# Large matmuls of two channels in a row, then the small ones of both

**Trace summary.** The page is one execution under the profiler, slowest core; times in us unless marked ns, Lnnn a source line. Parts: engine busy times, 40 slices in busy tenths (PEclk is TensorE's granted clock), DMA queues, the critical chain, the costliest instruction groups (busy, mean ns, idle before and its releaser), DMA issues. The chain is left out here.

```text
span 1149.1 us, 25891 instructions; the slowest of 8 cores (1128.1 to 1149.1 us)
## 1 busy us (share of the span) xinstructions
PE 968.4 (84%) x7464; PEld 865.1 (75%) x7464; DVE 652.2 (57%) x864; ACT 599.4 (52%) x912; POOL 428.8 (37%) x884
## 2 busy tenths in 40 slices
PE   4587599999288899999999687999999996787776
PEld 4586599998287899999999687999999996222222
DVE  3376576776033677777777243768777874222222
ACT  3265466665132566666666232667666663433333
POOL 0000000000255577776776255657767764000000
PEclk9798799999589899999999798999999998889999
DMA  9996299999877699999999775899999995999998
GB/s 232 255 267 168 86 342 342 341 331 337 244 229 212 164 261 262 273 240 267 269 262 263 220 234 155 226 259 273 266 262 269 272 264 156 304 325 304 315 305 246
DMA packets 130967, 295.88 MB, mean 257 GB/s; under 512 B 24324, under 2 KB 49503, under 8 KB 130816
## 3 DMA queue, kind: packets, MB, share of 16 engines
q1 hardware_dynamic: 123664, 269.26, 82.8%
q10 hardware_dynamic: 7168, 24.97, 7.3%
HBM read 201.17 MB, written 93.00 MB: 256 GB/s over the span
## 5 line engine op out<-in xcount | busy, mean ns | idle before, releaser
L554 PE MATMUL psC<-y_high,mat_high 128*128 128x256 f32 x1152 | 338.5, 294 | 21.8 <-POOL d_top L698 11.0
L554 PE MATMUL psC<-y_low,mat_high 128*128 128x256 f32 x1152 | 322.4, 280 | 0.0
L554 PE MATMUL psC<-y_high,mat_low 128*128 128x256 f32 x1152 | 322.0, 279 | 0.0
L638 DVE TENSOR_TENSOR y_low<-d,y_high 128x1024 fp32r<-128x1024 f32 x192 | 237.3, 1237 | 76.0 <-ACT y_high L598 66.3
L554 PEld LDWEIGHTS psC<-y_high,mat_high 128*128 128x128 f32 x1152 | 219.0, 190 | 25.7 <-issue 25.6
L554 PEld LDWEIGHTS psC<-y_high,mat_low 128*128 128x128 f32 x1152 | 219.9, 191 | 0.0
L554 PEld LDWEIGHTS psC<-y_low,mat_high 128*128 128x128 f32 x1152 | 218.2, 189 | 0.0
L598 ACT CAST y_high<-d 128x1024 fp32r<-128x1024 f32 x192 | 200.6, 1045 | 1.4 <-DMA d<-y_d 0.3
L756 PE MATMUL psD<-g,w_out 96*96 96x512 f32 x268 | 131.1, 639 | 46.8 <-ACT g L737 42.4
L612 ACT ACTIVATE shared<-psC 128x272 f32<-128x272 f32 x192 | 76.6, 399 | 179.7 <-DMA g_d<-shared 136.6
L540 PE MATMUL psC<-feat_high,y_low 128*128 128x192 f32 x432 | 108.3, 293 | 47.7 <-POOL y_low L682 47.5
(11 more groups left out here) (90 smaller groups left out, 1633.7 us busy)
## 6 DMA issues: line engine op xcount, KB each, us to landing
d<-y_d SPq DMA_DIRECT2D x384, 271.8 KB, 5.2
y_d<-y SPq DMA_DIRECT2D x64, 544.0 KB, 5.4
shared<-in_basis SPq DMA_DIRECT2D x108, 256.0 KB, 3.9
g<-g_d SPq DMA_DIRECT2D x33, 768.0 KB, 19.5
g_d<-shared SPq DMA_DIRECT2D x192, 104.0 KB
y_d<-y SPq DMA_DIRECT2D x64, 272.0 KB, 5.1
xp<-in_x_patches SPq DMA_DIRECT2D x17, 768.0 KB, 14.5
xr<-in_x_tiles SPq DMA_DIRECT2D x33, 384.0 KB, 16.6
```

The lines of the kernel that those rows point to most:

```text
L554: pe.matmul(out[:, j * NT:(j + NJ - 1) * NT], mat[mk][:, t // 2 % 2, start:start + 128], parts[yk][:, q % 2 * (NJ - 1) * NT:(q % 2 + 1) * ...
L638: v.tensor_tensor(split(y_low, t % L_RING), own_patches(t), split(y_high, t % H_RING).bitcast(F32), ALU.subtract).then_inc(low_set, 1)
```

**Starting point.**

- median of three runs: 1147.78 us
- the profiled execution's own time: 1150.68 us
- its span (slowest core, 7): 1149.1 us
- spans of the eight cores: 1128.1 to 1149.1 us
- busy: PE / DVE / ACT / POOL: 84% / 57% / 52% / 37%
- 780 to 840 us: PE / DVE / ACT / POOL busy: 59.12 / 46.87 / 41.85 / 46.61 us of 60
- 780 to 840 us: granted clock, DMA share, GB/s: 1.00, 1.01, 268
- loads d<-y_d, issue to landing, whole run: 5.2 us
- stores g_d<-shared, 780 to 800 us, issue to landing: 5.1 us

**Task.**

```python
x = einsum('oc,bchw->bohw', w_in, group_norm(x))       # 96 -> 384 channels, image 256x256, batch 4
xf = rfft2(patches of 8x8) * fft_filt
x = irfft2(xf)                                          # y: one 8x8 spectrum per patch
x12 = depthwise3x3(x, w_dw)
x1, x2 = x12[:, :192], x12[:, 192:]
x = gelu(relu(depthwise3x3(x1, w_dw3))) * relu(depthwise5x5(x2, w_dw5))
out = x_input + einsum('oc,bchw->bohw', w_out, x)
```

**Change tried.** TensorE does the large matmuls of an even channel and of the odd one behind it, and then side and top of both. A new semaphore, tiled, counts channels whose large matmuls are done, and y_high and y_low are released by it and no longer by the side matmuls. ScalarE and VectorE make the high and the low parts of two channels in each even step, ahead of the matrices of the next pair, and none in the odd step. Rings keep their sizes.

```diff
@@ tensor: tiles() returns its last matmul
                 wait(pe, gated, t - O_RING + 1)
-                tiles(t, 1)
-                pe.wait_ge(side_set, t // 2 + 1)
-                side(t, 0)
-                side(t, 1)
-                wait(pe, top_gated, t // TOPS - 1)
-                top(t).then_inc(top_done, 1)
+                tiles(t, 1).then_inc(tiled, 1)
+                for u in (t - 1, t) if t % 2 else ():
+                    pe.wait_ge(side_set, u // 2 + 1)
+                    side(u, 0)
+                    side(u, 1)
+                    wait(pe, top_gated, u // TOPS - 1)
+                    top(u).then_inc(top_done, 1)
@@ scalar
             def high(t):
...
-                wait(act, prod[1], t - H_RING + 1)
+                wait(act, tiled, t - H_RING + 1)
...
-                if t + AHEAD < HID:
-                    high(t + AHEAD)
-                if t % 2 == 0 and (t + 2) % CHUNK:
-                    matrices(t // 2 + 1)
+                if t % 2 == 0:
+                    for u in (t, t + 1):
+                        if u + AHEAD < HID:
+                            high(u + AHEAD)
+                    if (t + 2) % CHUNK:
+                        matrices(t // 2 + 1)
                 gelu(t)
@@ vector
             def low(t):
...
-                wait(v, prod[1], t - L_RING + 1)
+                wait(v, tiled, t - L_RING + 1)
...
-                if t % CHUNK + AHEAD < CHUNK:
-                    low(t + AHEAD)
-                if t % 2 == 0 and (t + 2) % CHUNK:
-                    matrices(t // 2 + 1)
+                if t % 2 == 0:
+                    for u in (t, t + 1):
+                        if u % CHUNK + AHEAD < CHUNK:
+                            low(u + AHEAD)
+                    if (t + 2) % CHUNK:
+                        matrices(t // 2 + 1)
                 gate(t)
```

**Forecast.** TensorE was taken to set the pace, nearly full. Loop plus stores gave 5.6 us a pair against 5.16: (5.6 - 5.16) x 96 = 42 us slower, a little less for DMA room; 1184 us, range 1158 to 1212.

**Outcome.** New time over old: 1.0525, so slower.

The changed kernel took 1209.47 us (median of four runs, 1208.04 to 1209.56), beside 1149.62 us for the kernel before on the same chip. The ratio is 1.0525 (95% interval 1.0497 to 1.0554): 60 us slower, where 1184 us and a range of 1158 to 1212 us were forecast. Medians are over all executions, among them some in which the cores of one half of the chip ran at a lower clock (1200.54 us once for the kernel before); the ratios leave those out, so a ratio need not be the quotient of two medians. The profiled execution's span is 1207.9 us (core 0), that of before 1149.1 us (core 7).

The account below looks back on a forecast made before the run.

Parts of the forecast that it names:

- Slower, by a loop through the ring of y_high: Three-slot y_high: second high waits for the first channel's large matmuls, then serial work, 5.5 us a pair; slower 0.85.
- The hand-overs, four of about 0.1 us: Steps between engines in the y_high loop, estimated at about 0.1 us each, raising 5.14 us to 5.5 us a pair.
- The three operations and the large matmuls: Loop without hand-overs: high 1.05, low 1.23, low matrices 0.66, one channel's large matmuls 2.20 us; 5.14 us together.
- Gelu held up by stores, about 0.1 us a pair: ScalarE: two gelus released at once leave the even channel's store less time in its three-slot ring; about 0.1 us a pair.
- The pair before, 5.16 us: TensorE's time for two channels in the kernel before, taken as 2 x 2.58 us.
- One changeover saved per pair, about 0.1 us: TensorE: small matmuls of two channels together remove one changeover per pair, about 0.1 us, some 10 us over 96 pairs.
- the other side: Hand-overs and lows shorter than counted, chain fits under TensorE's 5.06 us, only changeovers show: about 1138 us; faster 0.09.

**Why the prediction was right, and where it missed.**

The main cause of the 60 us: ScalarE makes the high part of an odd channel for the next pair in a slot that the even channel in flight must first leave, and the low matrices that the next pair needs first were put behind that channel's high and low. Large matmuls (2.38 us to the release), high, low, low matrices and the hand-over to TensorE then run one after the other, in 5.83 us a pair, and TensorE, which took 5.10 us for most pairs before and 5.32 us on average, stands still for the rest. With the matrices made between the two highs and between the two lows, and nothing else changed, the kernel took 1.0158 of the time before in place of 1.0525.

**Slower, by a loop through the ring of y_high: right.** The prediction said that the second high of a step waits until the first channel in flight has left its large matmuls, and that high, low and low matrices follow one after the other before the next pair can start. Three runs bear it out. Making the matrices between the two highs and lows broke the loop at one place. A fourth slot of y_high loosened it at another: the channels then took 16.5 us more than before, not 55, though the whole kernel took 1.0448, as its smaller basis ring slowed the making of matrices. TensorE's old order with the highs and lows in twos left it whole and took 1.0631.

**The hand-overs, four of about 0.1 us: too small.** This is the term that was mis-sized most. The loop was put at 5.5 us and measured 5.83. The three operations and the large matmuls were put at 5.14 us; what the loop takes beyond that came to 0.69 us and not 0.4. The high starts 2.38 us behind the first large matmul and not 2.20 (0.18 us), the low 0.17 us behind the high and the next pair 0.46 us behind the low matrices. Of these 0.81 us 0.12 go off again, as VectorE's two operations took less than counted. Most of it is the last one, 0.46 us from the low matrices to the matmul. TensorE had four waits in a row there, the low matrices first, and worked off the other three afterwards. With the low matrices waited for last the hand-over was 0.15 us and the kernel took 1.0304 of the time before. The Trainium skill, Perfetto Trace Analysis, section Identifying Dependency Chains, says that an instruction which waits on several engines may have separate semaphore instructions ahead of it; the trace agrees that such waits are work of their own, at (0.46 - 0.15) / 3 = 0.10 us each on average.

**Gelu held up by stores, about 0.1 us a pair: not in this kernel.** ScalarE waited for stores 0.4 us in 120, and 39.2 us before the change. The slower loop gives each store more time. The mechanism exists behind the first one: with the matrices in between, gelu waited for stores 26.7 us in 120. The two losses do not add, so this term stood in the sum wrongly.

**The pair before, 5.16 us: a single pair's worth, not the average.** The sum took one channel of 2.58 us, which nothing held up, twice. Over all pairs of that trace the average is 5.32 us. The sum was (5.6 - 5.16) x 96 = 42 us, from which a little was taken off, and the traces give (5.92 - 5.32) x 96 = 58 us. The errors did not all point the same way: the hand-overs were 0.29 us too small, the stores' 0.1 us was not there, the pair before was 0.16 us too short, and the average pair after is 0.09 us longer than the loop of 5.83. That the time, 1209 us, still lay in the range, 3 us below its upper end, owes something to luck.

**One changeover saved per pair, about 0.1 us: there, at half the size, and hidden by the loop.** In the changed kernel TensorE waited in every pair, and none took less than 5.82 us. With the matrices made between the two highs and lows, the shortest pairs took 4.99 us, and before the change 5.04 us. Of the 752 pairs counted on the eight cores 189 took less than 5.03 us, and none did before. So the new order of the matmuls saves 0.05 us in a pair that nothing holds up.

Too few pairs are free of other waits for that to pay. With both waits taken away (matrices in between, and four slots of gt so that gelu no longer waits for stores) the kernel took 1.0096 of the time before. The highs then waited for loads, 35.5 us in 120, and 0.3 us before the change. The DMA engines were full in both (shares of 1.00 and 1.01), and a load took 5.1 us there and 5.2 before. The likely cause is that highs in twos want the second load one channel sooner, out of a ring d that still has five slots; the other is that DMA is at its limit. Both are argued: no run gave d a sixth slot or changed the bytes. The 1138 us named for the other side was reached by no run.

**The profile's releaser was not the cause.** In the changed kernel it puts 51.4 us of TensorE's idle time down to gelu, which in the pair looked at ended 0.03 us after the low matrices. Waiting for the low matrices last, and for gelu ahead of them, cut the time by 25 us and made the low matrices the named releaser. Had TensorE waited for gelu, the order could not have brought the matmul 0.31 us nearer to the end of the low matrices, in 94 of 96 pairs.

**Open:** why the kernel is one per cent slower still when TensorE keeps its old order and only the highs and lows are made in twos. Its loop is 6.00 us and not 5.89. The low in the loop takes 1.32 us and not 1.23, which is 9 us over 96 pairs, and in 89 of the 96 pairs a small copy of GpSimd stands beside it that in the changed kernel comes earlier. That the copy is the reason is read from the traces; no run moved it.

**What to carry to other kernels.**

Before work is made in twos, write down the ring's release and follow it to the first thing that the next pair needs: with three slots and two channels in a lump, the second may start only when the first in flight is done, so whatever the next pair needs first must be made ahead of that second part and not behind it. Add up the loop with its hand-overs, compare it with the busiest engine's time for a pair, and take the longer; losses on parallel loops are not added. Where an engine waits for several semaphores in a row, put the one that is fulfilled last at the end.

**What the hardware showed that was not expected.**

Waits that are already fulfilled cost TensorE time when they stand behind the one that releases it: three cost 0.31 us a pair (0.10 us each on average), 25 us of the kernel. When they stand ahead of it they are hidden. The step from VectorE's end to TensorE's start was 0.15 us without them.

A copy of GpSimd that takes 0.18 us by itself took 1.00 us when it ran beside a low of VectorE, from 804.04 us to 0.05 us behind the low's end, and the low took 1.33 us and not 1.23.

Rings that seemed to have room had none: with y_high at four slots, one slot less for d (five to four) made the highs wait 38.1 us in 120 for loads, and one buffer less for the basis (four to three) made the second block of matrices 73.9 us in place of 61.2.

A bubble that repeats each pair on the engine that should be full is, in the Trainium skill, Perfetto Trace Analysis, section Optimization Strategy, a possible sign of too few buffers. The trace agrees for y_high, with its wait of 162.8 us for the large matmuls, and with the 39 us that the channels gained from a fourth slot. But most of the same bubble also went by making the low matrices ahead of the second low, with no buffer added.
